# Causal attention: the transposed query of two row tiles, formed straight from the transposed x

### What does this kernel compute?

```python
scores = jnp.einsum('bqe,bke->bqk', x @ W_qk, x) * SCALE      # SCALE = 1/sqrt(512)
scores = scores + (kpos - qpos) * alibi_slope[0]
scores = jnp.where(qpos >= kpos, scores, -jnp.inf)
attn = jax.nn.softmax(scores, axis=-1)
out = jnp.einsum('bqk,bkd->bqd', attn, x @ W_v.T)
x = _layernorm(x + out)
```

### What does the change do?

The query is formed already transposed: the chunks of W_qk are the stationary operand and 256 columns of the transposed x (two row tiles) the moving one, two chunks of the query's columns to a bank, so that a pair of row tiles has two halves of 24 matmuls each. ScalarE scales and writes the high part of a half, VectorE scales and subtracts for the low part; the row query and its turn are gone, and so is the turn's use of the ring "tr". A pair is formed in the odd rows i, both halves at the place where the query of row i+1 stood; in the even rows nothing stands there. The scores take the half of qT that belongs to their row. The scratch for dynamic DMA is set to 8192.

```diff
             if i == 0:
-                steps += [step("exps", 0), *splits, step("q", 1), *vs[0], step("qT", 1), *vs[1]]
+                steps += [step("exps", 0), *splits, *vs[0], *vs[1]]
             elif i < NT - 1:
-                turned = [*vs[0], step("qT", i + 1)]
-                steps += weighted(i - 1, ([step("exps", i), *splits, step("q", i + 1)], turned, [], vs[1]))
+                queries = [step("q", (i + 1) // 2, half) for half in range(2)] if i % 2 else []
+                steps += weighted(i - 1, ([step("exps", i), *splits, *queries], vs[0], [], vs[1]))
...
         if more:
-            between = [[step(name, 0, ahead=True)] for name in ("q", "qT", "v")] + [[]]
+            between = [[step("q", 0, half, ahead=True) for half in range(2)], [], [step("v", 0, ahead=True)], []]
...
-        qT = split("qT", [P, C, P])
-        q_row = sb("q_row", [P, D])
+        qT = split("qT", [P, C, PAIR])
...
# TensorE
-                        for c in range(C):
-                            last = product(pe, out[:], [t[:, c, i * P:(i + 1) * P] for t in xT],
-                                           [t[:, c, :] for t in wqk], c == 0, c == C - 1)
+                        for h in range(2):
+                            e = 2 * k + h
+                            for c in range(C):
+                                last = product(pe, out[:, h * PAIR:(h + 1) * PAIR],
+                                               [t[:, c, e * P:(e + 1) * P] for t in wqk],
+                                               [t[:, c, i * PAIR:(i + 1) * PAIR] for t in xT], c == 0, c == C - 1)
                         last.then_inc(q_full, 1)
-                    elif what == "qT":
-                        out_of_bank(pe, "mm", kind, n, ("q", ahead, i))
-                        out = taken(pe, "tr", kind, n, key)
-                        for c in range(C):
-                            last = pe.transpose(out[:, c * P:(c + 1) * P], q_row[:, c * P:(c + 1) * P], ident[:])
-                        last.then_inc(tr_full, 1)
...
# ScalarE
-                        act.activation(q_row[:], mmp[k][:], ACT.Copy, scale=float(D) ** -0.5).then_inc(mm_free[k], 1)
-                    elif what == "qT":
-                        act.wait_ge(tr_full, position("tr", kind, n, key) + 1)
-                        act.activation(qT[0][:], trp[bank_of("tr", kind, key)][:].rearrange("p (c n) -> p c n", c=C),
-                                       ACT.Copy).then_inc(tr_hi, 1)
+                        act.activation(qT[0][:, 2 * half:2 * half + 2, :], mmp[k][:].rearrange("p (c n) -> p c n", c=2),
+                                       ACT.Copy, scale=float(D) ** -0.5).then_inc(q_hi, 1)
...
# VectorE
-                        dve.tensor_tensor(qT[1][:], trp[k][:].rearrange("p (c n) -> p c n", c=C),
-                                          qT[0][:].bitcast(F32), ALU.subtract).then_inc(tr_free[k], 1)
+                        dve.scalar_tensor_tensor(qT[1][:, chunks, :], mmp[k][:].rearrange("p (c n) -> p c n", c=2),
+                                                 float(D) ** -0.5, qT[0][:, chunks, :].bitcast(F32),
+                                                 ALU.mult, ALU.subtract).then_inc(mm_free[k], 1)
...
-    nc = bacc.Bacc("TRN2", target_bir_lowering=False, num_devices=1)
+    nc = bacc.Bacc("TRN2", target_bir_lowering=False, num_devices=1, dynamic_dma_scratch_size=8192)
```

More of the change, by code:

```diff
@@ L40 @@
 HALF = 8
+PAIR = 2 * P
 NEG = -1.0e20
@@ L158, in attention_part @@
     KINDS = {"first": 1, "loop": B - 1, "last": 1}
-    PLANS = {"first": [step("xT", j) for j in range(LEAD)] + [step("q", 0), step("v", 0), step("qT", 0)],
+    PLANS = {"first": [step("xT", j) for j in range(LEAD)] + [step("q", 0, 0), step("q", 0, 1), step("v", 0)],
              "loop": loop_steps(True), "last": loop_steps(False)}
-    uses = {"tr": {kind: [s for s in plan if s[0] in ("qT", "pT")] for kind, plan in PLANS.items()},
+    uses = {"tr": {kind: [s for s in plan if s[0] == "pT"] for kind, plan in PLANS.items()},
             "mm": {kind: [s for s in plan if s[0] in ("q", "v") or (s[0] == "pv" and s[-1] == 0)]
@@ L255, in attention_part @@
         q_full = sem("a_q_full")
+        q_hi = sem("a_q_hi")
+        passed_q = sem("a_passed_q")
         v_hi = sem("a_v_hi")
@@ L403, in body @@
                     if what == "q":
-                        pe.wait_ge(xT_lo, b * NT + (FROM_ONE + i + 1))
+                        pe.wait_ge(xT_lo, b * NT + (FROM_ONE + 2 * i + 2))
                         out = taken(pe, "mm", kind, n, key)
-                        for c in range(C):
-                            last = product(pe, out[:], [t[:, c, i * P:(i + 1) * P] for t in xT],
-                                           [t[:, c, :] for t in wqk], c == 0, c == C - 1)
-                        last.then_inc(q_full, 1)
-                    elif what == "qT":
-                        out_of_bank(pe, "mm", kind, n, ("q", ahead, i))
-                        out = taken(pe, "tr", kind, n, key)
-                        for c in range(C):
-                            last = pe.transpose(out[:, c * P:(c + 1) * P], q_row[:, c * P:(c + 1) * P], ident[:])
-                        last.then_inc(tr_full, 1)
+                        for h in range(2):
[4 more added lines that the diff above has]
+                                               [t[:, c, i * PAIR:(i + 1) * PAIR] for t in xT], c == 0, c == C - 1)
+                        last.then_inc(q_full, 1)
                     elif what == "scores":
-                        if k == 0 and i > 0:
-                            out_of_bank(pe, "tr", kind, n, ("qT", False, i))
+                        if k == 0 and i > 0 and i % 2 == 0:
+                            for half in range(2):
+                                out_of_bank(pe, "mm", kind, n, ("q", False, i // 2, half))
                         earlier = CUM[i - 1] + k + 1 if i > 0 and k < NCH[i - 1] else 0
@@ L423, in body @@
                         for c in range(C):
-                            last = product(pe, scores[k][:, 0:w], [t[:, c, :] for t in qT],
+                            last = product(pe, scores[k][:, 0:w], [t[:, c, i % 2 * P:i % 2 * P + P] for t in qT],
                                            [t[:, c, k * 512:k * 512 + w] for t in xT], c == 0, c == C - 1)
@@ L453, in body @@
                 if kind != "last":
-                    out_of_bank(pe, "tr", kind, n, ("qT", kind == "loop", 0))
+                    for half in range(2):
+                        out_of_bank(pe, "mm", kind, n, ("q", kind == "loop", 0, half))
+                        pe.sem_inc(passed_q, 1)
                     out_of_bank(pe, "mm", kind, n, ("v", kind == "loop", 0))
@@ L486, in body @@
                     elif what == "q":
-                        act.wait_ge(q_full, b * NT + i + 1)
-                        k = bank_of("mm", kind, key)
-                        act.activation(q_row[:], mmp[k][:], ACT.Copy, scale=float(D) ** -0.5).then_inc(mm_free[k], 1)
-                    elif what == "qT":
-                        act.wait_ge(tr_full, position("tr", kind, n, key) + 1)
-                        act.activation(qT[0][:], trp[bank_of("tr", kind, key)][:].rearrange("p (c n) -> p c n", c=C),
-                                       ACT.Copy).then_inc(tr_hi, 1)
+                        half = part[0]
+                        if kind != "first":
+                            before = CUM[2 * i] if i > 0 else ROWS
+                            act.wait_ge(s_full, batch * ROWS + (FROM_ONE + before))
+                        act.wait_ge(q_full, 2 * (b * (NT // 2) + i) + half + 1)
+                        k = bank_of("mm", kind, key)
+                        act.activation(qT[0][:, 2 * half:2 * half + 2, :], mmp[k][:].rearrange("p (c n) -> p c n", c=2),
+                                       ACT.Copy, scale=float(D) ** -0.5).then_inc(q_hi, 1)
                     elif what == "pT":
@@ L564, in body @@
                            .then_inc(mm_free[k], 1)
-                    elif what == "qT":
-                        k = bank_of("tr", kind, key)
-                        dve.wait_ge(tr_hi, position("tr", kind, n, key) + 1)
-                        dve.tensor_tensor(qT[1][:], trp[k][:].rearrange("p (c n) -> p c n", c=C),
-                                          qT[0][:].bitcast(F32), ALU.subtract).then_inc(tr_free[k], 1)
+                    elif what == "q":
+                        half = part[0]
+                        k = bank_of("mm", kind, key)
+                        dve.wait_ge(q_hi, 2 * (b * (NT // 2) + i) + half + 1)
+                        chunks = slice(2 * half, 2 * half + 2)
+                        dve.scalar_tensor_tensor(qT[1][:, chunks, :], mmp[k][:].rearrange("p (c n) -> p c n", c=2),
+                                                 float(D) ** -0.5, qT[0][:, chunks, :].bitcast(F32),
+                                                 ALU.mult, ALU.subtract).then_inc(mm_free[k], 1)
```

### Where does the old version spend its time?

The page is one execution under the profiler, slowest core; times in us unless marked ns, Lnnn a source line. Parts: engine busy times, 40 slices in busy tenths (PEclk is TensorE's granted clock), DMA queues, the critical chain, the costliest instruction groups (busy, mean ns, idle before and its releaser), DMA issues.

```text
span 2967.1 us, 50087 instructions
## 1 busy us (share of the span) xinstructions
PE 2778.9 (94%) x16768; PEld 2327.6 (78%) x16768; DVE 1563.2 (53%) x5057; ACT 1110.8 (37%) x2527; POOL 488.5 (16%) x753
## 2 busy tenths in 40 slices
PE   7999999999999999969999999999999999999995
PEld 4878888888788878857887887788778877887874
DVE  2433343334333433325566676667666766676665
ACT  1322232223222222126554454445444544454541
POOL 2110011001110111000121221122112211221123
PEclk9999999999999999988999999999999999999997
DMA  4210121001100210030111101110111011101100
GB/s 145 68 36 24 34 69 40 29 33 58 50 26 25 72 40 29 22 129 15 42 40 45 55 26 41 45 55 24 43 45 55 23 43 45 54 24 43 31 22 29
DMA packets 58626, 131.64 MB, mean 44 GB/s; under 512 B 7377, under 2 KB 10065, under 8 KB 58450
## 3 DMA queue, kind: packets, MB, share of 16 engines
q1 hardware_dynamic: 42114, 75.81, 8.2%
q0 software_dynamic: 16336, 53.77, 5.2%
HBM read 92.58 MB, written 36.98 MB: 44 GB/s over the span
## 4 chain that ended last, share of the span: by engine, by line
PE 38%; DVE 7%; ACT 5%; issue 4%; POOL 1%; DMA 0%; DVEq 0%; SPq 0%; ACTq 0%; POOLq 0%
PE p_mmp L56 8%; PE p_mmp L57 8%; PE p_mmp L58 8%; PE p_mmp L1024 5%; PE p_trp L1012 4%; PE p_trp L960 3%; ACT post_probs L1095 3%; DVE post_probs L1164 2%; PE p_mmp L1030 1%; PE p_scores L1000 1%; DVE post_hid L1261 1%; DVE post_x2T_lo L1146 1%; ACT post_vT_hi L1072 1%; DVE post_vT_lo L1146 1%; DVE post_x1T_lo L1146 0%
## 5 line engine op out<-in xcount | busy, mean ns | idle before, releaser
L1088 ACT ACTIVATE post_pT<-p_trp 128x512 f32<-128x512 f32 (+1 forms) x384 | 196.2, 526 | 468.9 <-PE p_trp L1012 464.0
L1095 ACT ACTIVATE post_probs<-post_probs,post_shift 128x154 f32<-128x154 f32 x1024 | 334.3, 412 | 52.6 <-DVE post_shift L1168 52.5
L502 ACT ACTIVATE attn_pT_hi<-a_trp 128x512 fp32r<-128x512 f32 (+3 forms) x160 | 85.0, 532 | 555.2 <-PE a_trp L432 555.0
L1164 DVE CUSTOM_DVE_ANT_0 post_probs<-p_scores,post_mask_row 128x154 f32<-128x154 f32 x1024 | 253.0, 313 | 55.4 <-issue 42.5
L1024 PE MATMUL p_mmp<-post_vm,post_pT 128*128 128x33 f32 x2048 | 243.2, 274 | 0.5 <-ACT post_pT L1088 0.3
L1024 PEld LDWEIGHTS p_mmp<-post_vm,post_pT 128*128 128x128 f32 x2048 | 242.3, 194 | 1.3 <-issue 1.3
L56 PE MATMUL scores<-attn_xT_hi,attn_qT_lo 128*128 128x512 f32 (+3 forms) x640 | 231.7, 362 | 7.8 <-issue 5.0
L58 PE MATMUL scores<-attn_xT_hi,attn_qT_hi 128*128 128x512 f32 (+3 forms) x640 | 232.7, 364 | 0.0
L57 PE MATMUL scores<-attn_xT_lo,attn_qT_hi 128*128 128x512 f32 (+3 forms) x640 | 232.4, 363 | 0.0
L56 PE MATMUL a_mmp<-attn_v_hi,attn_pT_lo 128*128 128x512 f32 x544 | 222.6, 409 | 1.8 <-DVE attn_pT_lo L575 1.8
L583 DVE CUSTOM_DVE_ANT_0 attn_probs<-scores,attn_alibi 128x512 f32<-128x512 f32 (+3 forms) x160 | 97.9, 612 | 229.2 <-PE scores L58 223.8
(11 more groups left out here) (210 smaller groups left out, 6447.5 us busy)
## 6 DMA issues: line engine op xcount, KB each, us to landing
attn_x_in<-xT_tiles_in SPq DMA_DIRECT2D x64, 256.0 KB, 2.7
attn_res<-x_rows_in POOLq DMA_DIRECT2D x64, 256.0 KB, 2.9
x<-attn_res POOLq DMA_DIRECT2D x64, 256.0 KB, 2.3
post_x<-x SPq DMA_DIRECT2D x16, 1024.0 KB, 6.8
post_x_res<-x SPq DMA_DIRECT2D x64, 256.0 KB, 3.3
result<-post_y POOLq DMA_DIRECT2D x64, 256.0 KB, 2.4
post_kT<-ctx_kT SPq DMA_DIRECT2D x16, 308.0 KB, 3.6
post_vm<-ctx_vm SPq DMA_DIRECT2D x16, 264.0 KB, 2.7
```

The costliest lines, as they stand in the source:

```text
L1088: act.activation(pT[at % 2][:, first:first + heads, :], trp[k][:, 0:heads * P].rearrange("p (c n) -> p c n", c=heads), ACT.Copy) \
L1095: act.activation(head, head, ACT.Exp, bias=shift[:, at % 2, j:j + 1], scale=float(DH) ** -0.5).then_inc(exp_done, 1)
L1164: dve.tensor_tensor_reduce(probs[n % 2][:, j * CTX:(j + 1) * CTX], scores[:, j // 2, at:at + CTX], mask_row[:], 1.0, CUT, ALU.add, ALU.max ...
```

### What were the times without the change?

| | before |
|---|---|
| median of 3 runs | 2974.6 us (2970.28 to 2976.65) |
| span of the profiled execution | 2967.1 us |
| TensorE busy | 2778.9 us (94%) |
| VectorE busy | 1563.2 us (53%) |
| ScalarE busy | 1110.8 us (37%) |
| TensorE busy from 200 to 400 us | 197.37 of 200 us |
| TensorE busy from 800 to 1000 us | 200.00 of 200 us |
| projection of the query (wqk), matmuls of 128x512 | 768 |
| turns of the row query (line 414), 128x128 | 256 |

### Did it help?

Change in run time: +0.86%.

The kernel became slower: 3000.3 us (2997.13 to 3001.29, 4 runs) after 2973.97 us (2970.28 to 2976.65, 4 runs). The ratio is 1.0086, with a 95% interval of 1.0071 to 1.0100, so +26.3 us by the medians.

What follows compares the result with a forecast made beforehand. The prediction took TensorE to bound the kernel in the attention stage. Turns removed, narrower matmuls and new gaps summed as -28 + 7 + 42 = +21 us, giving 2996 us, with 2979 to 3013 us 8 times in 10.

Steps and rivals of the forecast that it cites:

- The turns of the row query: Attention stage, TensorE: removing 64 turns of a row query saves 0.44 us each, 28 us in all.
- The projection in 256 columns instead of 512: Attention stage, TensorE: the same columns in twice as many matmuls, 48 instead of 24 in each of 32 pairs, add 7 us.
- The gaps of the even rows: Rows 2, 4, ... 14, before the first v product: TensorE waits 1.5 us for pT_lo, 28 times, 42 us.
- The cause inside a gap: Even rows: VectorE reaches pT_lo late, still taking the scores' last reduction, the maximum and the normalised row of two rows earlier.
- the longer cover in odd rows: Odd rows, two projection halves before the first v product: gains nothing, since the single projection already hid the pT_lo wait.

### Why was the prediction right, and where its steps were off?

The main cause of the slowdown is the order. When the query of two rows is formed in every odd row, nothing stands between the first turn of the softmax weights (their transpose on TensorE) and the first product with v in rows 2, 4, ... 14, and TensorE waits there for the low part of the turned weights, pT_lo: 38.6 us in 29 waits, where the kernel before had one of 1.8 us. With the products that form v moved into those places and no other work changed, the 28 new waits went away and the kernel took 2944.49 us instead of 3000.3 us.

- **The turns of the row query were forecast to save 28 us.** With the turn alone left out of the kernel before, it took 26.4 us less. The trace has 4.4 us of new waits for the low part of the query in that kernel, which the forecast didn't have.
- **The projection in 256 columns instead of 512 was forecast to cost 7 us.** With that alone changed it cost 9.5 us by the medians. In the traces the matmuls themselves cost what was forecast: the projection of a row took 2.95 us in 24 narrow matmuls and 2.84 us in 12 wide ones, 7.0 us for 64 rows, and runs of both kernels at the same granted clock of 0.976 lie 7.0 us apart. The forecast had no term for the clock, which was 0.9752 on average over the runs of the narrow kernel and 0.9762 over those of the kernel before. Whether the narrow matmuls have a part in that is open.
- **The gaps of the even rows were forecast at 1.5 us each, 42 us in all.** Taking the two single changes from the measured +26.3 us leaves 26.3 + 26.4 - 9.5 = 43.2 us for the order. The trace gives 36.8 us of new waits, 1.31 us each, and 0.25 us more for each that it doesn't count as idle: 43.7 us, 1.56 us each.
- **The cause inside a gap was for the most part wrong.** The forecast said that pT_lo comes late because VectorE still has the last reduction, the maximum and a normalised row to do. With the normalised row put behind pT_lo, the waits fell only from 38.6 to 34.4 us, and not by the 12.6 us that its 0.45 us in each of 28 rows would give. Most of the gap is the chain from the turn to its high part on ScalarE (0.60 us) and then its low part on VectorE (0.69 us), with the steps between them. In rows 4, 8 and 12 of the changed kernel pT_lo starts 0.03 us after its high part ends, so no queue delays it, and over all 28 gaps VectorE's queue adds some 5 of the 43.7 us. The size was right because it was read from when pT_lo ended in a row of before, which holds for any cause; within that, 1.5 us was chosen between the 1.3 us of that row and the 1.8 us of the one wait in the trace. The cause could have been read there too: in row 9 of before the high part was written until 520.56 us, and pT_lo started at 520.67 us, 0.11 us later:

```profile
519.96 0.60 ACT L502 ACTIVATE attn_pT_hi<-a_trp 128x512 fp32r<-128x512 f32 x1 [9.47 <-PE a_trp L432]
```

- **That the longer cover in odd rows buys nothing** held: the kernel before had no wait for pT_lo in these rows, so there was none to save.
- **The smaller DMA scratch** was given no part in the sum. It was not run alone. The kernel with the v products moved has it too, and the other differences of that kernel from the one before, the turns (-26.4 us), the narrow projection (+9.5 us) and some old waits that its order took away (about -13.2 us), make -30.1 us where -29.4 us were measured, so little is left for it.

The Trainium skill, on the page "TensorE: Matmul & The Clock Gate", section "Back-to-back issue gap", gives 518 cycles for 512 columns and 262 for 256 at the full clock. An estimate from that page is therefore 6 cycles, 2.5 ns, for each wide matmul cut in two, 1.9 us for the 768 of them. The trace doesn't agree: 2.95 us against 2.84 us for a row is 9 ns for each, 7.0 us for the 768. The same section's sustained 131 ns for 512 columns is not what this stream of loads and matmuls shows either; its wide matmuls started 0.227 to 0.231 us apart.

What stays open: of the 30.8 us between the two profiled executions, 10.3 us lie in the second stage, which the change leaves alone. That stage took 1674.8 us in the profile of before and 1685.1 us after, and in the four other kernels, with the same work in it, 1675.6 to 1685.0 us. Its mean granted clock was 0.97 in the two shortest of the six (1674.8 and 1675.6 us) and 0.96 in the four others. So it belongs to how single executions differ, and not to the change as far as these runs show. The attention stage by itself ends 20.5 us later, which leaves 20.5 + 22.2 - 9.3 = 33.4 us for the order when the same sum is made from the ends of that stage in single profiles. These profiles differ in the clock: up to the end of that stage, TensorE was granted the lower of its two levels (1.2 GHz, 0.50 of the full clock) for 20.5 us before, 10.2 us after the change, and 27.3 us each without the turns and with the narrow projection. If half of these times was lost, the sum becomes an estimated 45.3 us. So the order cost 43 to 45 us once the clock is allowed for; its sign and cause don't hang on that.

### What carries over to other kernels?

Before independent work is merged into larger pieces that come half as often, look at what it hid where it stood: a step that is cheap by its own duration may be the filler of a wait that the trace before hardly shows, because it is nearly always covered (here it was exposed once, for 1.8 us). The size of such a wait can be read beforehand, from when the awaited operand was finished in the trace of before, set against when its consumer could start without the filler. If pieces are merged, move other independent work (here the v products) into the places that become empty: the change and the refilled order together were worth 29 us, and the change alone cost 26 us.

### What did the runs show of the hardware?

A turn's result reached TensorE again, by way of ScalarE's high part and VectorE's low part, 2.1 us after the turn began (549.49 to 551.59 us), even with VectorE free: 0.60 us and 0.69 us of work on the two engines, and 0.8 us for the turns themselves and the steps from engine to engine. An idle time reported ahead of a product behind turns was about 0.25 us shorter than what its start was put off by (1.27 and 1.52 us). In the second stage the granted clock over stretches of 200 us was 0.97 to 1.00 with the same work, for instance 0.97 here in the changed kernel:

```profile
1420.50:1620.50 200.00, 192.96 (x1393) 164.76 (x1393) 120.39 (x463) 100.33 (x245) 38.86 (x49) 1.00 0.13 40
1620.50:1820.50 200.00, 189.32 (x1341) 161.86 (x1340) 134.78 (x492) 98.02 (x243) 43.11 (x58) 0.97 0.12 40
```

The corresponding stretch of before was at 0.99. What sets it was not tried.
